# One output store per pair of units in an attention stage: what a change of layout does to the order of the queues

## The chip, the cores and the metric

The kernel runs on one core of a Trainium2 chip. Its time is the device time of one execution in microseconds (us), the median of several. TensorE (PE) multiplies, VectorE (DVE), ScalarE (ACT) and GpSimd (POOL) do the elementwise work, and SyncE (SP) issues nearly all DMAs of this kernel. Each engine works through its own list of instructions in order and waits on semaphores.

## The reference

Eight sequences of 256 tokens with 512 features go through six layers, each with a layer norm ahead and a residual behind: a feed-forward layer with a low-rank update, a masked linear layer, the first one again, a gated feed-forward layer, an attention layer and the gated feed-forward layer again. Nearly two thirds of the time are the attention:

```
q_c = (x Wq_down) Wq_up      128 heads x 4      q_r = x Wq_rope   128 heads x 64
k_c = (x Wkv_down) Wk_up     128 heads x 4      k_r = x Wk_rope   64, shared by the heads
v_c = (x Wkv_down) Wv_up     128 heads x 4
scores = (q_c k_c + q_r k_r) / sqrt(68);  P = softmax(scores);  out = P v_c;  x = x + out Wo
```

A head has only 4 value columns. What the change touches is `P v_c` and the way of its result to HBM.

## The kernel before

Everything is fp32 in and out; products that need it are made of a high and a low half (fp32r), and `P` is kept as two fp16 halves `PH` and `PL`.

**Units.** The attention loop (functions `sync_step`, `pool_step`, `pe_step`, `act_step`, `dve_step`, one for each engine) runs over 256 units. A unit is one pair of heads and one token group of 512 tokens, which is two sequences of 256. Four units (token groups 0 to 3) make up one pair of heads, eight units a turn of the loop (`TURN`, step number `k` from 0 to 7), and there are 32 turns. The loop is software pipelined: in step `k` the PE computes the maxima for unit k-1 (L1242), the rope queries for unit k (L54 to L56 out of `XAH`, `XAL`, `WRH`, `WRL`), and the scores for unit k-3 (L1303, L1304). ACT takes the exponentials and casts them to `PH` (L1318, L1322), POOL makes `PL` (L1164).

**P.V.** In even steps only, the PE multiplies `P` of two units (k-6 and k-5) with the values (L1277): 32 matmuls with 32 weight columns each, that is 8 rounds over the four column groups of the array, into the 128 partitions of the bank half `PVO`. Before the change a column group `j` stands for one head and one sequence of the unit (h = j // 2, b = j % 2). Both units add into the same 32 rows, which are (4 value dimensions) x (4 terms) x (2 units): a value tile carries its 16 numbers in every second column and zeros in the others, and the odd unit's tile is shifted by one column. The 4 terms are three bf16 parts of the value (high, middle, low) and a column of ones, which gives the softmax sum. DVE then copies `PVO` to `OSB` (L1357).

**The values' tiles.** For each pair of units POOL splits 64 values per partition into the three bf16 terms, with four instructions in an odd step (`split_values`: L1188, L1191, L1194, L1197), each waiting for the one ahead. They write `VST` with a step of 8 bf16 elements (16 bytes).

**The stores.** In odd steps SP stores `OSB` to `att` in HBM (L1155): four DMAs, one for each column group, of 32 rows of 1 KB.

**What sets the order on SP.** All of the following are one queue, in this order in each step `k`: copy the high half of the queries of unit k-1 across partitions (L1108, waits for ACT's L1332 of unit k-1); at k = 0 and 4 load the next rope weights (L1114); load the terms of unit k from `exk` and `exq` (L1123, L1125, twice L1130 and L1132, after the scores of unit k-4 are done), which the PE's maxima in step k+1 wait for; write the row of negated maxima of unit k-2 into `X1` (L1136, waits for DVE's L1361 in this step); at k = 4 store settled results (L1027); at k = 6 wait for all stores of `att` of the turn before and load these sums back for the division (L1015, L1020, 512 KB); and in odd steps the four stores (L1155).

**Once in each turn** the sums of four heads are divided by the softmax sum and split again, by DVE (L1034) and POOL (L1038 to L1055), and stored; the output projection reads them after the last turn (`load_ot`, L1005).

Of the kernel before, what the change touches and what calls it, by code (L numbers as in the profile page):

```python
# [5 lines left out]
F32 = mybir.dt.float32  # L6
F32R = mybir.dt.float32r
F16 = mybir.dt.float16
BF16 = mybir.dt.bfloat16
# [5 lines left out]
P = 128  # L15
TOK, D = 2048, 512
NT = TOK // P
G = 4
GT = NT // G
# [18 lines left out]
HD, ROPE = 4, 64  # L38
# [5 lines left out]
NV = 3  # L44
VR = NV * HD
OR = 16
LIFT = math.log(16.0) / SC
NTERM = NV + 1
# [10 lines left out]
def build(nc, x, wT, mwT, maskT, a_er, b_er, coef, scal, bias, ffw, wdown, wqu, wku, wvu, wrope, wo, out):  # L59
    ctx = ExitStack()  # L60
    with ctx:
# [3 lines left out]
        def sbuf(stack, name, shape, dt):  # L65
            return stack.enter_context(nc.sbuf_tensor(name, shape, dt))
# [62 lines left out]
        set_b = ExitStack()  # L129
# [2 lines left out]
        X1 = sbuf(set_b, "X1", [P, G, 2, GW], F32R)  # L132
        OSB = sbuf(set_b, "OSB", [P, 2, S], F32)
        VR = sbuf(set_b, "VR", [P, 2 * GT, 2, HD], F32)
        sbuf(set_b, "b_gap", [P, 448], F32)
        XAH = sbuf(set_b, "XAH", [P, DC, TOK], F32R)
        XAL = sbuf(set_b, "XAL", [P, DC, TOK], F32R)
        K1 = sbuf(set_b, "K1", [P, TOK], F32R)
# [1 line left out]
        X2 = sbuf(set_b, "X2", [P, G, 2, GW], F32R)  # L140
        WRH = sbuf(set_b, "WRH", [P, 2, DC * P], F32R)
        WRL = sbuf(set_b, "WRL", [P, 2, DC * P], F32R)
        NM = sbuf(set_b, "NM", [8, 2, P], F32R)
        WRAW = sbuf(set_b, "WRAW", [P, 2, DC * P], F32)
        VST = sbuf(set_b, "VST", [P, 2, 2 * (64 * GT + 1)], BF16)
        VA = sbuf(set_b, "VA", [P, NT, H * HD], F32)
        PL = sbuf(set_b, "PL", [P, G, 4 * 512], F16)
        MXS = sbuf(set_b, "MXS", [P, 2, 8], F32)
        b_xn = sbuf(set_b, "b_xn", [P, 2, D], F32)
        set_b.close()  # L150

# [566 lines left out]
        def project_pool(pool):  # L718
            pool.wait_ge(sp1["w_loaded"], 16 * 7)
            nc.gpsimd.tensor_scalar(b_wdh[:, :, :], b_wd[:, :].rearrange("p (c n) -> p c n", c=DC), 1.0, 1.0, ALU.mult,  # L720
                                    ALU.mult).then_inc(sp1["wd_high"], 1)
            for n in range(3):
                nc.gpsimd.tensor_scalar(b_uph[n], b_up[n], 1.0, 1.0, ALU.mult, ALU.mult).then_inc(sp1["up_high"], 1)
            inverse_root(pool, sb, 1)
            split_rope(pool, 0, 0, 0, 0)
            pool.wait_ge(m["wr_low"], 1)
            nc.gpsimd.memset(K1[ROPE:96, :].bitcast(F32), 1.0).then_inc(m["ones"], 1)
            pool.wait_ge(m["ones"], 1)
            nc.gpsimd.memset(VST[:, :, :], 0.0).then_inc(m["vst_init"], 1)
            pool.wait_ge(m["vst_init"], 1)  # L730
            for a in range(2):
                for b in range(2):
                    ones = values(a)[:, b, :, :, :, NV]
                    nc.gpsimd.memset(ones, 1.0).then_inc(m["vst_init"], 1)
            for g in range(2, G):
                inverse_root(pool, sb, g)

        def values(a):

            return VST[:, a, :].rearrange("p (g n) -> p g n", g=2)[:, :, 0:64 * GT].rearrange(  # L740
                "p g (t h d e u) -> p g t h d e u", t=GT, h=2, d=HD, e=NTERM)[:, :, :, :, :, :, 0]

        def value_tile(t, n, h):

            at = 64 * GT * (t % 2) + 64 * n + 32 * h
            return VST[:, t // 2, at:at + 32]

        def project_sync(sp):
            sp.wait_ge(sa["stored"], 16 * G)
# [261 lines left out]
        def load_terms(sp, i):  # L1011

            for x in sums_out:
                sp.wait_ge(x, i * (TURN // G * 64))
            sp.sem_inc(m["waited"], 1)  # L1015
            if isinstance(i, int) and i == 1:
                sp.wait_ge(sb["transposed"], NT)
            else:
                sp.wait_ge(o["settled"], i * 16 - 16)
            sp.dma_start(terms[:, :, :],  # L1020
                         att[:, bass.ds(i * 4 - 4, 4)].rearrange("c h d e n -> (h d) c (e n)")
                         ).then_inc(o["terms_in"], 16)
# [81 lines left out]
        def sync_step(sp, i, k):  # L1104
# [44 lines left out]
            if active(i, k, 6) and k % 2 == 1:  # L1149
                sp.wait_ge(m["pv_out"], pairs_of(i, k - 6))  # L1150
                p6, t6 = (i * 2 + (k - 6) // G), (k - 6) % G - 1
                for j in range(4):
                    h, b = j // 2, j % 2
                    parts = att[2 * t6 + b:2 * t6 + b + 3:2, bass.ds(p6 * 2 + h, 1)].rearrange("g a d e n -> (a d e) g n")
                    sp.dma_start(parts, OSB[32 * j:32 * (j + 1), t6 // 2, :]).then_inc(sums_out[t6 // 2], 16)  # L1155

        def pool_step(pool, i, k):
            if active(i, k, 2) and k % 2 == 1:
# [15 lines left out]

        def split_values(pool, i, k):
            a, pair = (k - 3) % G // 2, i * 2 + (k - 3) // G
            raw = VA[:, 2 * GT * a:2 * GT * (a + 1), bass.ds(pair * 8, 8)].rearrange(
                "p (g t) (h d) -> p g t h d", g=2, h=2)
            rest = VR[:, :, :, :].rearrange("p (g t) h d -> p g t h d", g=2)
            done = i * (TURN // 2 * 4) + 2 * (k - 3)  # L1180

            def term(e):
                return values(a)[:, :, :, :, :, e]
# [12 lines left out]
            pool.sem_inc(m["waited"], 1)  # L1196
            nc.gpsimd.tensor_tensor(term(2), rest, term(1), ALU.subtract).then_inc(m["vst"], 1)  # L1197
# [35 lines left out]
        def pe_step(pe, i, k):  # L1233
# [32 lines left out]
            if active(i, k, 5) and k % 2 == 0:  # L1266
                wait_unit(pe, m["p_low"], i, k, 5, 2, 2)
                pe.wait_ge(m["vst"], pairs_of(i, k - 5) * 4)
                if active(i, k, 7):
                    pe.wait_ge(m["pv_out"], pairs_of(i, k - 7))  # L1270
                for u in (k - 6, k - 5):
                    for kt in range(2):
                        for half_p in (PH, PL):
                            for j in range(4):
                                h, b = j // 2, j % 2
                                at = 1024 * b + 512 * kt + S * h
                                last = nc.tensor.matmul(PVO[32 * j:32 * (j + 1), :], value_tile(u % G, 2 * b + kt, h),  # L1277
                                                        half_p[:, u % G, at:at + S],
                                                        start=(u == k - 6 and kt == 0 and half_p is PH),
                                                        stop=(u == k - 5 and kt == 1 and half_p is PL))  # L1280
# [55 lines left out]
        def dve_step(dve, i, k):  # L1336
# [15 lines left out]
            if active(i, k, 5) and k % 2 == 0:  # L1352
                a = (k - 6) % G // 2
                dve.wait_ge(m["pv"], pairs_of(i, k - 5))
                if active(i, k, 9):
                    dve.wait_ge(sums_out[a], i * (TURN // G * 64) + ((k - 10) // G + 1) * 64)
# [107 lines left out]
        with nc.Block() as block:  # L1464
            @block.sync
            def _(sp):
                sp.dma_start(WRAW[:, 0, :], wrope[0]).then_inc(m["wraw_loaded"], 16)
                project_sync(sp)
                sp.wait_ge(m["ones"], 1)
                steps(sp, sync_step)  # L1470
                out_sync(sp)

            @block.gpsimd
            def _(pool):
                project_pool(pool)
                pool.wait_ge(m["vst_init"], 5)
                pool.wait_ge(sp1["v_out"], NT)
                steps(pool, pool_step)
                out_pool(pool)

            @block.vector
            def _(dve):
                project_dve(dve)
                steps(dve, dve_step)
                out_dve(dve)

            @block.scalar
            def _(act):
                project_act(act)
                steps(act, act_step)  # L1490
                out_act(act)

            @block.tensor
            def _(pe):
                project_pe(pe)

                pe.wait_ge(sp1["v_out"], NT)
                pe.wait_ge(sp1["ex_low"], NEX * G)
                pe.wait_ge(sp1["k_low"], G)
                steps(pe, pe_step)  # L1500
                out_pe(pe)
# [55 lines left out]
```

## Time and profile before

| what | value |
|---|---|
| median of three runs | 2752.51 us (2751.08 to 2757.29) |
| profiled execution, its time | 2752.53 us |
| profiled execution, its span | 2750.7 us |
| PE, POOL, ACT, DVE busy | 96%, 62%, 59%, 57% of the span |
| attention loop | about 650 to 2316 us of the span |
| one turn of it | 51.4 us |

The span goes from the first to the last instruction; the time lies 1.8 us above it. An engine's busy share is an average over stages of different kinds: for this change the attention loop counts, and the short stretch behind it in which the last sums go to HBM, come back, are divided, and go out and back again before the output projection can end.

### The profile page before, as it was taken

The numbers are of one execution on the slowest core, as the hardware profiler recorded it, in microseconds if no ns is written. First come the engines' busy times: TensorE is split into PE (matmuls) and PEld (weight loads), VectorE is DVE, ScalarE is ACT, GpSimd is POOL, SyncE is SP. The second block draws the span as 40 slices with busy tenths as digits, with TensorE's granted clock in tenths as the row PEclk, the third lists the DMA queues.
The fourth block names the chain that finished last, engine by engine and source line by source line (L and its number), as shares of the span: only waits on it lengthen the run. The fifth ranks groups of instructions, "written<-read, shape, count | busy, mean of one in ns | idle before, by whom it ended". The sixth has DMA issues, their size and how long they took to land.

```text
span 2750.7 us, 55382 instructions
## 1 busy us (share of the span) xinstructions
PE 2643.9 (96%) x16052; PEld 2134.8 (78%) x16052; DVE 1570.1 (57%) x2757; ACT 1612.8 (59%) x1984; POOL 1693.9 (62%) x1455
## 2 busy tenths in 40 slices
PE   7999999988999999999999999999999997899999
PEld 5878888866877778777777777777787775788887
DVE  7772223165767767777767767767776772322222
ACT  3331222165888888888888888888888884121221
POOL 2442000012899999999999999999999995620000
PEclk9999999998999999999999999999999998999999
DMA  3212000044333433333333334334334336510000
GB/s 134 58 52 71 16 15 15 1 176 159 88 87 93 98 87 95 96 91 94 92 91 96 90 91 96 90 91 98 89 93 95 91 90 196 168 32 11 15 16 16
DMA packets 128841, 224.97 MB, mean 82 GB/s; under 512 B 31121, under 2 KB 57745, under 8 KB 128146
## 3 DMA queue, kind: packets, MB, share of 16 engines
q1 hardware_dynamic: 126674, 220.07, 30.3%
q10 hardware_dynamic: 2112, 4.19, 0.4%
q8 instruction: 31, 0.51, 0.1%
q14 instruction: 24, 0.20, 0.0%
HBM read 103.55 MB, written 52.43 MB: 57 GB/s over the span
## 4 chain that ended last, share of the span: by engine, by line
PE 41%; SPq 24%; issue 6%; DMA 5%; POOL 1%; ACT 1%; DVE 1%; ACTq 0%; POOLq 0%; DVEq 0%
PE psum L54 9%; PE psum L55 8%; PE psum L56 8%; SPq L1155 5%; PE psum L1242 4%; PE psum L1304 4%; PE psum L1303 4%; DMA X<-exq 4%; SPq L1130 3%; SPq L1136 3%; SPq L1132 3%; SPq L1125 3%; PE psum L1277 3%; SPq L1108 2%; SPq L1123 2%
## 5 line engine op out<-in xcount | busy, mean ns | idle before, releaser
L1164 POOL TENSOR_TENSOR PL<-PB,PH 128x1024 f16<-128x1024 f32 x512 | 1088.7, 2146 | 56.7 <-ACT PH L1322 53.7
L1342 DVE TENSOR_REDUCE MXS<-psum 128x2 f32<-128x512 f32 x1024 | 656.8, 682 | 50.3 <-PE psum L1242 27.7
L1322 ACT CAST PH<-PB 128x1024 f16<-128x1024 f32 x512 | 535.9, 1047 | 44.0
L1318 ACT ACTIVATE PB<-psum 128x1024 f32<-128x1024 f32 x512 | 523.6, 1023 | 20.3 <-POOL PL L1164 12.4
L54 PE MATMUL psum<-XAH,WRH 128*128 128x512 f32 x1024 | 410.1, 400 | 1.0 <-ACT VA L907 0.7
L1303 PE MATMUL psum<-X,K 89*128 89x512 f32 x1024 | 406.2, 397 | 1.6 <-DMA X<-X 1.0
L1304 PE MATMUL psum<-X,K 128*128 128x512 f32 x1024 | 407.7, 398 | 0.0
L55 PE MATMUL psum<-XAH,WRL 128*128 128x512 f32 x1024 | 403.9, 394 | 0.0
L56 PE MATMUL psum<-XAL,WRH 128*128 128x512 f32 x1024 | 403.3, 394 | 0.0
L1242 PE MATMUL psum<-K,X 72*128 72x256 f32 x2048 | 352.3, 294 | 29.7 <-DMA X<-exq 24.7
L1242 PEld LDWEIGHTS psum<-K,X 72*128 72x128 f32 x2048 | 292.8, 190 | 84.6 <-issue 41.3
L495 ACT ACTIVATE SG<-psum 128x512 f32<-128x512 f32 x88 | 52.6, 598 | 513.7 <-PE psum L56 513.7
L345 POOL TENSOR_TENSOR rstd<-veps,minus_half 128x4 f32<-128x4 f32 x24 | 26.0, 1082 | 532.3 <-DVE veps L332 512.3
L515 DVE TENSOR_TENSOR HF<-psum,SG 128x512 f32<-128x512 f32 x88 | 60.9, 692 | 481.1 <-ACT SG L495 481.1
L1331 ACT CAST X<-psum 64x512 fp32r<-64x512 f32 x256 | 148.6, 580 | 257.8 <-PE psum L56 257.8
L1370 DVE TENSOR_TENSOR X<-psum,X 64x512 fp32r<-64x512 f32 x256 | 173.0, 676 | 186.5 <-ACT X L1331 186.5
L54 PE MATMUL psum<-XTH,WH 128*128 128x512 f32 x704 | 274.6, 390 | 3.2 <-DVE XTL L382 3.2
L56 PE MATMUL psum<-XTL,WH 128*128 128x512 f32 x704 | 274.6, 390 | 0.0
L55 PE MATMUL psum<-XTH,WL 128*128 128x512 f32 x704 | 274.6, 390 | 0.0
L1303 PEld LDWEIGHTS psum<-X,K 89*128 89x128 f32 x1024 | 195.2, 191 | 46.6 <-issue 2.4
L1304 PEld LDWEIGHTS psum<-X,K 128*128 128x128 f32 x1024 | 194.9, 190 | 45.5
L56 PEld LDWEIGHTS psum<-XAL,WRH 128*128 128x128 f32 x1024 | 193.0, 189 | 44.4
(135 smaller groups left out, 4258.9 us busy)
## 6 DMA issues: line engine op xcount, KB each, us to landing
X<-X SPq DMA_DIRECT2D x256, 256.0 KB, 2.9
RAW<-in_ffw SPq DMA_DIRECT2D x44, 384.0 KB, 3.1
WRAW<-in_wrope SPq DMA_DIRECT2D x64, 256.0 KB, 3.1
att<-OSB SPq DMA_DIRECT2D x512, 32.0 KB, 1.9
b_xn<-att SPq DMA_DIRECT2D x32, 512.0 KB, 5.5
exq<-X SPq DMA_DIRECT2D x16, 512.0 KB, 4.3
exk<-X SPq DMA_DIRECT2D x16, 512.0 KB, 3.7
K<-exk SPq DMA_DIRECT2D x256, 32.0 KB
```

What stands on the lines that cost most here:

```text
L54: nc.tensor.matmul(out, hi_w, hi_x, start=first, stop=False)
L55: nc.tensor.matmul(out, lo_w, hi_x, start=False, stop=False)
L56: return nc.tensor.matmul(out, hi_w, lo_x, start=False, stop=last)
L1164: nc.gpsimd.tensor_tensor(PL[:, k % G, half_at], PB[:, b, :], PH[:, k % G, half_at], ALU.subtract).then_inc(m["p_low"], 1)
L1242: last = nc.tensor.matmul(MX[j % 2][:, S * q:S * (q + 1)], X1[0:HI_ROWS, t1, h, S * b + P * q:S * b + P * (q + 1)], K1[0:HI_ROWS, GW * t1 ...
L1303: nc.tensor.matmul(both, K1[0:KROW + 1, ks], X1[0:KROW + 1, t3, :, qs], start=True, stop=False)
L1304: last = nc.tensor.matmul(both, K2[:, ks], X2[:, t3, :, qs], start=False, stop=True)
L1318: nc.scalar.activation(PB[:, b, :], ST[b], ACT.Exp, scale=SC).then_inc(m["exps"], 1)
L1322: nc.scalar.copy(PH[:, slot, 1024 * b:1024 * (b + 1)], PB[:, b, :]).then_inc(m["p_high"], 1)
L1331: nc.scalar.copy(X1[0:ROPE, tg, 0, :], QR[0:ROPE, :]).then_inc(m["q_high1"], 1)
L1342: nc.vector.tensor_reduce(MXS[:, (k - 1) % 2, 2 * j:2 * j + 2], MX[j % 2].rearrange("p (q n) -> p q n", q=2), AXX, ALU.max).then_inc(m["ma ...
L1370: nc.vector.tensor_tensor(X2[0:ROPE, tg, 0, :], QR[0:ROPE, :], X1[0:ROPE, tg, 0, :], ALU.subtract)
```

## The change

The column groups get another meaning: `j` now stands for one unit and one sequence (u = k-6 + j // 2, b = j % 2), and both heads add into the same 32 rows, (2 heads) x (4 dimensions) x (4 terms). A value tile of head 0 has its 16 numbers in columns 0 to 15 and zeros behind, one of head 1 has zeros ahead and its numbers in columns 16 to 31. With that, the 128 rows of `OSB` lie as they are in `att` (sequence, head, dimension, term), and one DMA of 128 rows replaces four of 32. The semaphores count 16 for a pair of units in place of 64. `VST` gets another shape (3072 bytes for each partition in place of 2056, and a step of 4 elements, 8 bytes, where POOL writes); `MXS` and `NM` move into a gap to make room. One memset of ones replaces four, once in the program.

```diff
-        VST = sbuf(set_b, "VST", [P, 2, 2 * (64 * GT + 1)], BF16)
+        VST = sbuf(set_b, "VST", [P, NT, 2, 3 * OR], BF16)
...
-        def values(a):
-            return VST[:, a, :].rearrange("p (g n) -> p g n", g=2)[:, :, 0:64 * GT].rearrange(
-                "p g (t h d e u) -> p g t h d e u", t=GT, h=2, d=HD, e=NTERM)[:, :, :, :, :, :, 0]
-        def value_tile(t, n, h):
-            at = 64 * GT * (t % 2) + 64 * n + 32 * h
-            return VST[:, t // 2, at:at + 32]
+        def values(t0, t1):
+            return VST[:, t0:t1, :, 0:OR].rearrange("p t h (d e) -> p t h d e", e=NTERM)
+        def value_tile(n, h):
+            block = VST[:, n, :, :].rearrange("p h c -> p (h c)")
+            return block[:, 32 * h:32 * (h + 1)]
...
-                sp.wait_ge(x, i * (TURN // G * 64))
+                sp.wait_ge(x, i * (TURN // G * 16))
...
-                for j in range(4):
-                    h, b = j // 2, j % 2
-                    parts = att[2 * t6 + b:2 * t6 + b + 3:2, bass.ds(p6 * 2 + h, 1)].rearrange("g a d e n -> (a d e) g n")
-                    sp.dma_start(parts, OSB[32 * j:32 * (j + 1), t6 // 2, :]).then_inc(sums_out[t6 // 2], 16)
+                sp.dma_start(att[2 * t6:2 * t6 + 4, bass.ds(p6 * 2, 2)].rearrange("c h d e n -> c (h d e) n"),
+                             OSB[:, t6 // 2, :]).then_inc(sums_out[t6 // 2], 16)
...
-                for u in (k - 6, k - 5):
-                    for kt in range(2):
-                        for half_p in (PH, PL):
+                for kt in range(2):
+                    for half_p in (PH, PL):
+                        for h in range(2):
                             for j in range(4):
-                                h, b = j // 2, j % 2
+                                u, b = k - 6 + j // 2, j % 2
...
-                                last = nc.tensor.matmul(PVO[32 * j:32 * (j + 1), :], value_tile(u % G, 2 * b + kt, h),
+                                last = nc.tensor.matmul(PVO[32 * j:32 * (j + 1), :],
+                                                        value_tile(u % G * GT + 2 * b + kt, h),
```

## Rows read from the trace of the kernel before

**Rows 1.** The page: span, then each engine's busy us, share and instructions.

```profile
span 2750.7 us, 55382 instructions
PE 2643.9 (96%) x16052; PEld 2134.8 (78%) x16052; DVE 1570.1 (57%) x2757; ACT 1612.8 (59%) x1984; POOL 1693.9 (62%) x1455
```

**Rows 2.** Window: PE, PEld, DVE, ACT, POOL busy us (x), PE clock, DMA share, GB/s.

```profile
800.00:1200.00 400.00, 393.74 (x2821) 317.84 (x2810) 283.00 (x498) 323.94 (x373) 368.81 (x319) 1.00 0.38 92
...
sum 1200.00, PE 1179.65 PEld 950.89 DVE 850.42 ACT 973.50 POOL 1105.65; mean PE 393.22 PEld 316.96 DVE 283.47 ACT 324.50 POOL 368.55
```

**Rows 3.** Waits of the PE, 690 to 2290 us: waited for, us, times, longest.

```profile
PE psum L1242 <- DMA X<-exq: 24.7, 28, 1.3
...
PE psum L1303 <- DMA X<-X: 1.0, 1, 1.0
PE psum L1277 <- POOL PL L1164: 0.5, 1, 0.5
```

**Rows 4.** PE in order of time: start, us, line, shape, count, [idle before <- releaser].

```profile
1175.96 0.64 PE L1242 MATMUL psum<-K,X 72*128 72x256 f32 x4
...
1181.70 0.64 PE L1242 MATMUL psum<-K,X 72*128 72x256 f32 x4
...
1188.56 0.64 PE L1242 MATMUL psum<-K,X 72*128 72x256 f32 x4
...
1201.14 0.64 PE L1242 MATMUL psum<-K,X 72*128 72x256 f32 x4
...
1207.85 0.73 PE L1242 MATMUL psum<-K,X 72*128 72x256 f32 x4 [0.84 <-DMA X<-exq]
```

**Rows 5.** SP's queue in order of time, steps 3 and 5 to 7 of a turn.

```profile
1175.50 0.53 SPq L1108 DMA_DIRECT2D X<-X  x1
...
1178.56 0.28 SPq L1132 DMA_DIRECT2D X<-exq  x1
...
1192.79 2.91 SPq L1155 DMA_DIRECT2D att<-OSB  x4
1195.83 0.54 SPq L1108 DMA_DIRECT2D X<-X  x1
...
1199.22 0.73 SPq L1136 DMA_DIRECT2D X<-NM  x1
1200.39 0.66 SPq L1020 DMA_DIRECT2D b_xn<-att  x1
1201.16 0.53 SPq L1108 DMA_DIRECT2D X<-X  x1
...
1204.37 0.28 SPq L1132 DMA_DIRECT2D X<-exq  x1
```

**Rows 6.** ACT, then DVE, in order of time: what SP's L1108 and L1136 wait for.

```profile
1174.89 0.59 ACT L1332 CAST X<-psum 64x512 fp32r<-64x512 f32 x1
...
1193.22 0.59 ACT L1332 CAST X<-psum 64x512 fp32r<-64x512 f32 x1
...
1200.07 0.58 ACT L1332 CAST X<-psum 64x512 fp32r<-64x512 f32 x1
1197.76 0.27 DVE L1361 TENSOR_SCALAR NM<-psum 8x128 fp32r<-8x128 f32 x1
```

**Rows 7.** Chain of waits, 1200 to 1240 us: start, us, what.

```profile
1204.37 3.37 DMA X<-exq
```

**Rows 8.** DMA issues of the page: KB each, us to landing; then busy by slice, 1199 to 1209.

```profile
X<-X SPq DMA_DIRECT2D x256, 256.0 KB, 2.9
att<-OSB SPq DMA_DIRECT2D x512, 32.0 KB, 1.9
b_xn<-att SPq DMA_DIRECT2D x32, 512.0 KB, 5.5
DMA  1001000000098997996999999795300040031031
```

**Rows 9.** SP's lines: duration ns min/median/max, first and last start.

```profile
L1155 SPq DMA_DIRECT2D att<-OSB x512: 556/592/3186, 692.2 to 2318.0; - x171
...
L1020 SPq MOVE b_xn<-att x29: 38/38/38, 789.0 to 2228.3; - x29
```

**Rows 10.** Groups by line and form: busy us, mean ns, idle before.

```profile
L1277 PE MATMUL psum<-PH,VST 128*32 128x256 f16 x2048 | 122.2, 276 | 5.9 <-POOL PL L1164 5.2
L1188 POOL CAST VST<-VA 128x64 bf16 x116 | 54.9, 474 | 0.0
L1191 POOL TENSOR_TENSOR VR<-VA,VST 128x64 f32<-128x64 bf16 x116 | 41.1, 354 | 21.9 <-POOL VST L1188 21.9
L1194 POOL CAST VST<-VR 128x64 bf16<-128x64 f32 x128 | 60.6, 474 | 21.7 <-POOL VR L1191 21.7
L1197 POOL TENSOR_TENSOR VST<-VR,VST 128x64 bf16<-128x64 f32 x128 | 62.9, 491 | 23.1 <-POOL VST L1194 23.1
```

**Rows 11.** Waits of POOL, 800 to 2200 us.

```profile
POOL VR L1191 <- POOL VST L1188: 20.6, 109, 0.2
POOL VST L1197 <- POOL VST L1194: 19.6, 109, 0.2
POOL VST L1194 <- POOL VR L1191: 18.3, 109, 0.2
...
POOL b_xn L1050 <- POOL b_xn L1046: 5.3, 27, 0.2
```

**Rows 12.** Chain of waits behind the loop, 2313 to 2346 us.

```profile
2314.47 1.02 PE psum L1277 x32
...
2315.51 0.44 DVE OSB L1357
...
2315.97 0.56 SPq L1155
...
2317.97 6.85 DMA att<-OSB
...
2324.89 8.26 DMA b_xn<-att
```

**Rows 13.** Windows behind the loop, columns as in rows 2.

```profile
2320.00:2330.00 10.00, 5.89 (x26) 4.53 (x25) 0.00 (x0) 0.00 (x0) 0.00 (x0) 0.89 1.04 370
```

**Rows 14.** Waits of the PE behind the loop, whole span.

```profile
PE psum L54 <- DMA OT<-att_n: 18.7, 1, 18.7
```

More of the change, by code:

```diff
@@ L134, in build @@
         VR = sbuf(set_b, "VR", [P, 2 * GT, 2, HD], F32)
-        sbuf(set_b, "b_gap", [P, 448], F32)
+        MXS = sbuf(set_b, "MXS", [P, 2, 8], F32)
+        NM = sbuf(set_b, "NM", [8, 2, P], F32R)
+        sbuf(set_b, "b_gap", [P, 176], F32)
         XAH = sbuf(set_b, "XAH", [P, DC, TOK], F32R)
@@ L142, in build @@
         WRL = sbuf(set_b, "WRL", [P, 2, DC * P], F32R)
-        NM = sbuf(set_b, "NM", [8, 2, P], F32R)
         WRAW = sbuf(set_b, "WRAW", [P, 2, DC * P], F32)
-        VST = sbuf(set_b, "VST", [P, 2, 2 * (64 * GT + 1)], BF16)
+        VST = sbuf(set_b, "VST", [P, NT, 2, 3 * OR], BF16)
         VA = sbuf(set_b, "VA", [P, NT, H * HD], F32)
         PL = sbuf(set_b, "PL", [P, G, 4 * 512], F16)
-        MXS = sbuf(set_b, "MXS", [P, 2, 8], F32)
         b_xn = sbuf(set_b, "b_xn", [P, 2, D], F32)
@@ L728, in project_pool @@
             pool.wait_ge(m["ones"], 1)
-            nc.gpsimd.memset(VST[:, :, :], 0.0).then_inc(m["vst_init"], 1)
+            nc.gpsimd.memset(VST[:, :, :, :], 0.0).then_inc(m["vst_init"], 1)
             pool.wait_ge(m["vst_init"], 1)
[L731 to L734, printed above, removed]
+            nc.gpsimd.memset(values(0, NT)[:, :, :, :, NV], 1.0).then_inc(m["vst_init"], 1)
             for g in range(2, G):
                 inverse_root(pool, sb, g)
-        def values(a):
-            return VST[:, a, :].rearrange("p (g n) -> p g n", g=2)[:, :, 0:64 * GT].rearrange(
-                "p g (t h d e u) -> p g t h d e u", t=GT, h=2, d=HD, e=NTERM)[:, :, :, :, :, :, 0]
-        def value_tile(t, n, h):
-            at = 64 * GT * (t % 2) + 64 * n + 32 * h
-            return VST[:, t // 2, at:at + 32]
+        def values(t0, t1):
[3 more added lines that the diff above has]
+            return block[:, 32 * h:32 * (h + 1)]
         def project_sync(sp):
@@ L1176, in split_values @@
             a, pair = (k - 3) % G // 2, i * 2 + (k - 3) // G
-            raw = VA[:, 2 * GT * a:2 * GT * (a + 1), bass.ds(pair * 8, 8)].rearrange(
-                "p (g t) (h d) -> p g t h d", g=2, h=2)
-            rest = VR[:, :, :, :].rearrange("p (g t) h d -> p g t h d", g=2)
+            raw = VA[:, 2 * GT * a:2 * GT * (a + 1), bass.ds(pair * 8, 8)].rearrange("p t (h d) -> p t h d", h=2)
+            rest = VR[:, :, :, :]
             done = i * (TURN // 2 * 4) + 2 * (k - 3)
             def term(e):
-                return values(a)[:, :, :, :, :, e]
+                return values(2 * GT * a, 2 * GT * (a + 1))[:, :, :, :, e]
             if active(i, k, 7):
@@ L1270, in pe_step @@
                     pe.wait_ge(m["pv_out"], pairs_of(i, k - 7))
-                for u in (k - 6, k - 5):
-                    for kt in range(2):
-                        for half_p in (PH, PL):
+                for kt in range(2):
+                    for half_p in (PH, PL):
+                        for h in range(2):
                             for j in range(4):
-                                h, b = j // 2, j % 2
+                                u, b = k - 6 + j // 2, j % 2
                                 at = 1024 * b + 512 * kt + S * h
-                                last = nc.tensor.matmul(PVO[32 * j:32 * (j + 1), :], value_tile(u % G, 2 * b + kt, h),
+                                last = nc.tensor.matmul(PVO[32 * j:32 * (j + 1), :],
+                                                        value_tile(u % G * GT + 2 * b + kt, h),
                                                         half_p[:, u % G, at:at + S],
-                                                        start=(u == k - 6 and kt == 0 and half_p is PH),
-                                                        stop=(u == k - 5 and kt == 1 and half_p is PL))
+                                                        start=(kt == 0 and half_p is PH and h == 0),
+                                                        stop=(kt == 1 and half_p is PL and h == 1))
                 last.then_inc(m["pv"], 1)
@@ L1355, in dve_step @@
                 if active(i, k, 9):
-                    dve.wait_ge(sums_out[a], i * (TURN // G * 64) + ((k - 10) // G + 1) * 64)
+                    dve.wait_ge(sums_out[a], i * (TURN // G * 16) + ((k - 10) // G + 1) * 16)
                 nc.vector.tensor_copy(OSB[:, a, :], PVO).then_inc(m["pv_out"], 1)
@@ L1475, in _ @@
                 project_pool(pool)
-                pool.wait_ge(m["vst_init"], 5)
+                pool.wait_ge(m["vst_init"], 2)
                 pool.wait_ge(sp1["v_out"], NT)
```

## The prediction, made before the changed kernel was run

> **What bounds the kernel now.** I read the page first: the PE is busy 96% of the span and no other engine over 62% [rows 1]. So a change pays only where the PE stands still. The windows of the attention loop come next: of each 400 us the PE is busy 393.2 at full clock (1.00), POOL 368.6, ACT 324.5, DVE 283.5 [rows 2]. A turn is 51.4 us (the register move ahead of L1020, once a turn, runs from 789.0 to 2228.3 in 29 pieces: 1439.3 / 28, in [rows 9]), so the PE idles 6.8 / 400 x 51.4 = 0.87 us in each. The table of the PE's waits says on what: 24.7 us in 28 waits, 0.88 each and 1.3 at most, of L1242 for the loads of `exq`; all its other waits in the loop are some 2 us together [rows 3]. That is one stall in nearly every turn, and it is the whole of what can be won in the loop.
>
> Where in the turn it sits is read from the PE in order of time [rows 4]: steps 3 and 4 take 5.74 and 6.86 us (without and with P.V), and 0.84 us of standing still comes behind step 7, ahead of the maxima that need unit 7's loads. Why these are late is read from SP's queue [rows 5] against what it waits for [rows 6]. In step 3 SP starts L1108 at 1175.50, the moment ACT's L1332 ends (1174.89 + 0.59): SP is waiting, not behind. Its last `exq` load goes out at 1178.56, 2.60 us into the PE's step. In step 7 the same load goes out at 1204.37, 3.23 us into the step, and takes 3.37 us to land [rows 7]. Both delays come from step 6. There L1108 starts at 1195.83, though ACT was done at 1193.81: the four stores of step 5 held the queue from 1192.79 to 1195.70. So step 6 runs late, its L1136 starts at 1199.22 though DVE's row was there at 1198.03, and L1020, the 512 KB load of the sums, goes out at 1200.39, right ahead of step 7's loads. The slices of the DMA engines from 1199 to 1209 us show them at 9 tenths from about 1201.7 to 1205.5 [rows 8]: step 7's loads stand behind these 512 KB and the 256 KB of L1108.
>
> **The change part by part.**
>
> *Stores (SP).* Four issues become one in each odd step. Before, the four take 2.91 us; one takes 0.59 [rows 9]. The new one has 128 rows of 1 KB; the same line's 32 rows bound its issue from below (0.56), L1020's 512 such rows from above (0.66 in [rows 5]). I take 0.62. SP gets back 2.3 us in each odd step, 9.2 us a turn. In most steps this is worth nothing, as SP only waits longer for ACT or for the PE's scores. In step 6 it counts: L1108 can start when ACT is done, 1193.8 in place of 1195.8; L1136 then starts when DVE is done, 1198.0 in place of 1199.2; so L1020 goes out 1.2 us earlier. L1108 of step 7 starts at 1200.65 (ACT's end) in place of 1201.16, 0.5 us earlier, and as in step 3 the last `exq` load follows at 2.60 us into the step, 1203.74, 0.63 us earlier. How much earlier it lands lies between 0.5 us (only its own issue moves) and more than 1.2 us (what stands ahead of it in the DMA engines moves by 1.2, and landing falls back toward the 1.9 us of a small transfer in [rows 8]). The stall needs 0.88. I take the upper end, since the 512 KB are what fills the engines in that stretch: the stall goes, 28 x 0.88 = 24.7 us. Of these I count 24, for the first and the longest (1.3).
>
> *What is late next.* The PE with no stall needs 393.2 / 400 x 51.4 = 50.5 us a turn. POOL needs 368.6 / 400 x 51.4 = 47.4 us of work and, in the four splits and in L1050, waits for itself: 63.8 us in 1400, 2.3 us a turn [rows 11]. That is 49.7, so the PE still binds, by 0.8 us.
>
> *The stored bytes.* 128 KB at once in place of four times 32. Landing is between the 1.9 us of 32 KB and the 2.9 us of L1108's 256 KB. DVE needs it 25 us later. The wait ahead of L1020 comes 5 us behind the issue of step 5: covered. If that cover were gone, it would be 1 us a turn.
>
> *P.V (PE).* 32 matmuls of 256 columns and 32 weight loads before and after, the same four column groups in the same rotation, 276 ns each [rows 10], overlapped to 1.02 us for the 32 [rows 12]. Zero. An order of heads inside the halves could cost or give something only if two column groups clashed, of which there is no sign in the order j = 0 to 3 that stays. Bounds: 5% of the 1.02 us either way, for 128 pairs, 6.5 us; I take 0, where the rows stand.
>
> *The splits (POOL).* Four instructions for each pair, the same 64 elements; only the step in `VST` changes, from one even step of 16 bytes to 4 elements at 8 bytes and a jump. Today the three that write `VST` take 474, 474 and 491 ns, the one that writes plain memory 354 [rows 10]. L1188 reads rows of 8 and L1194 plain memory, for the same 474, so a broken run alone costs nothing on the reading side. Bounds for each: 137 ns less (491 to 354, plain) and 137 ns more. I take 0. While POOL does not bind, neither moves the time. The Trainium skill ("GPSIMD Engine Reference", section on performance pitfalls for Q7 kernels) says that reading SBUF with a step over 8 bytes costs about 2.9 cycles an element in place of 1.9. By that rule L1191 and L1197, which read `VST`, get cheaper, and the sum stays as it is; no row of before has a step of 8 bytes to compare.
>
> *Behind the loop.* The last pair's sums are on the path that ends the kernel [rows 12]: copy at 2315.51, four issues from 2315.97 to the last at 2317.97, 6.85 us until it lands, then the load (8.26). One store goes out at 2315.97, 2.0 us earlier. Bounds: 0, if landing is set by the 4 MB that ACT's queue loads beside it (the DMA engines are full, 1.04, from 2320 to 2330 in [rows 13]); 2.0 + 6.85 - 1.9 = 6.9 if it lands as fast as elsewhere. I take 2.0; the PE waits 18.7 us there [rows 14], so all of it is on the path. The Trainium skill ("DMA: Bandwidth & Descriptors", section "Anatomy of one DMA") gives a DMA a fixed 2 us and its bytes at 436 GB/s on top: an estimate by it is 0.2 us more for 128 KB than for 32, and 1.8 us in place of 2.0; the row's 6.85 shows that contention, not this, sets it here.
>
> *Others.* Three memsets fewer once, in a stretch where POOL waits: zero. `MXS` and `NM` elsewhere: zero. The stall of 1.0 us for L1108's copy [rows 3] lies in the last turn behind three stores; a 3.4 us wait for POOL follows, which would absorb it: zero.
>
> Sum: 24 + 2 = 26 us off the profiled execution's 2752.53 (span 2750.7), which is the median within 0.02: **2726.5 us**.
>
> **Rivals.**
>
> *A, half of it.* Only the issue moves the landing: 0.5 of the 0.88 us go, 14 us, and 2 behind the loop: 2736.5. For it: the engines are full with the same bytes in the same stretch. Against it: L1020 moves by 1.2 us, twice as far as the loads.
>
> *B, hidden anyway.* The stall is one of bandwidth: 512 + 256 KB and the new store's 128 KB meet the loads wherever SP puts them, and it stays at 0.88: 2750.5, no change. Against it: in step 3, with L1108's 256 KB just ahead and a queue on time, no stall.
>
> *C, slower: POOL becomes the bound.* Place: the 16 splits of a turn. Price: x ns on each. POOL's 49.7 + 16x passes the PE's 50.5 at x = 50 ns, passes today's 51.4 at x = 106. At the bound of 137, the turn is 51.9, 0.5 x 32 = 16 us more, less 2 behind the loop: 2766.5. For it: writing with a step already costs 120 to 137 ns over plain memory, and the new pattern has a jump after every 4 elements. Against it: the step is half as wide.
>
> **How the numbers follow.** The forecast (2722 to 2733) gets 0.58, A 0.20, B 0.12, C 0.10. What can be told from no change is 0.2%, 5.5 us. Forecast and A are faster, B is the same, C slower: 0.78, 0.12, 0.10. The range takes in the forecast's bounds (below: 4 to 5 us more behind the loop) and A with its spread: 2720 to 2744.
>
> **What would show it.** SP's L1155 once per odd step, 0.56 to 0.66 us, x128. L1108 of step 6 right behind ACT's L1332, and L1020 within 0.3 us behind the end of L1136, which starts with DVE's row. The PE's wait for `exq` under 4 us in all, the turn 50.5 to 50.6 us. The PE's wait for `OT` near 16.7. POOL's splits within 50 ns of 474, 354, 474 and 491. Wrong if the wait for `exq` stays with L1020 earlier (B), if the PE waits for POOL or ACT in every turn (C), or if the 32 matmuls of L1277 no longer take 1.02 us.

## The result, and the profile after

The changed kernel takes 2718.3 us (median of four runs, 2717.6 to 2718.5), the kernel before 2753.3 in the same comparison: ratio 0.9871, 95% interval 0.9854 to 0.9888. That is 35 us off, where 26 were forecast, and 1.7 us below the stated range. (Absolute times of the experiments come from three later comparisons, in which the kernel before has 2749.2, 2753.4 and 2753.8 us; the ratios are each to the kernel before of the same comparison.)

The page of the kernel after: span, busy times, and two groups of its fifth part.

```profile
span 2716.4 us, 54299 instructions
...
PE 2634.3 (97%) x16052; PEld 2138.6 (79%) x16052; DVE 1572.8 (58%) x2757; ACT 1610.6 (59%) x1984; POOL 1647.0 (61%) x1452
...
L1298 PE MATMUL psum<-X,K 128*128 128x512 f32 x1024 | 407.8, 398 | 0.0
...
L1235 PE MATMUL psum<-K,X 72*128 72x256 f32 x2048 | 348.9, 293 | 3.9 <-ACT X L1326 3.8
```

The first matmuls of a step (L1235, L1242 before) idled 29.7 us on the page before, 24.7 of it for `exq` [rows 3]; now 3.9, of which none for `exq`. The windows of the loop, columns as in [rows 2]:

```profile
800.00:1200.00 400.00, 400.00 (x2874) 325.26 (x2873) 290.04 (x510) 332.98 (x384) 365.74 (x328) 1.00 0.38 95
...
sum 1200.00, PE 1200.00 PEld 975.85 DVE 870.43 ACT 996.40 POOL 1097.49; mean PE 400.00 PEld 325.28 DVE 290.14 ACT 332.13 POOL 365.83
```

The PE no longer stands still at all in these 1200 us. POOL's share fell too (368.6 to 365.8), though each window now holds more turns: its work has become less. The turn is (2192.8 - 786.9) / 28 = 50.21 us, from the same register move as in [rows 9]:

```profile
L1148 SPq DMA_DIRECT2D att<-OSB x128: 543/622/2280, 691.9 to 2279.8; - x128
...
L1016 SPq DMA_DIRECT2D b_xn<-att x32: 633/670/688, 736.4 to 2289.2; - x32
...
L1016 SPq MOVE b_xn<-att x29: 38/38/38, 786.9 to 2192.8; - x29
```

SP's queue after, steps 6 and 7 of a turn, answering [rows 5] (L1104 is L1108 before, L1128 is L1132, L1132 is L1136, L1016 is L1020):

```profile
1183.40 0.52 SPq L1104 DMA_DIRECT2D X<-X  x1
...
1187.59 0.70 SPq L1132 DMA_DIRECT2D X<-NM  x1
1188.73 0.67 SPq L1016 DMA_DIRECT2D b_xn<-att  x1
1190.22 0.52 SPq L1104 DMA_DIRECT2D X<-X  x1
...
1193.24 0.28 SPq L1128 DMA_DIRECT2D X<-exq  x1
```

and what it waits for, and the PE's steps (ACT, DVE and PE in order of time):

```profile
1182.79 0.58 ACT L1326 CAST X<-psum 64x512 fp32r<-64x512 f32 x1
...
1189.61 0.59 ACT L1326 CAST X<-psum 64x512 fp32r<-64x512 f32 x1
...
1187.29 0.27 DVE L1355 TENSOR_SCALAR NM<-psum 8x128 fp32r<-8x128 f32 x1
...
1190.68 0.64 PE L1235 MATMUL psum<-K,X 72*128 72x256 f32 x4
...
1196.40 0.64 PE L1235 MATMUL psum<-K,X 72*128 72x256 f32 x4
```

In step 6 L1104 starts 0.03 us after ACT ends (1183.37), and L1132 0.03 after DVE (1187.56). The 512 KB go out 1.95 us ahead of the PE's step 7 (1190.68); before it was 0.75 (1200.39 against 1201.14). The last `exq` load follows 2.56 us into the step, before 3.23. Step 7 takes 5.72 us.

POOL's splits, by line and form, answering [rows 10]:

```profile
L1184 POOL TENSOR_TENSOR VR<-VA,VST x128: 323/327/333, 648.0 to 2257.2; 128x64 f32<-128x64 bf16 x116, 128x64 f32<-128x64 f32 x12
...
L1190 POOL TENSOR_TENSOR VST<-VR,VST 128x64 bf16<-128x64 f32 x128 | 44.3, 346 | 23.0 <-POOL VST L1187 23.0
...
L1187 POOL CAST VST<-VR 128x64 bf16<-128x64 f32 x128 | 42.9, 335 | 21.6 <-POOL VR L1184 21.6
```

491 became 346, 474 became 335 (and 339 for the first), 354 became 327: about 0.45 us less for each pair. Behind the loop, from the chain of waits, answering [rows 12]:

```profile
2278.31 1.02 PE psum L1270 x32
2279.35 0.43 DVE OSB L1351
2279.80 9.35 DMA att<-OSB
...
2289.22 8.43 DMA b_xn<-att
...
2306.23 11.70 DMA XTL<-att_n
```

The 32 matmuls of P.V still take 1.02 us. The store is out 2 us earlier after the copy, and lands later: 2289.15 - 2278.31 = 10.84 us behind the start of the last P.V, where before it was 10.35.

**A table of steps.** The most telling view is one made by hand: from the PE in order of time, the distance between the first L1242 (L1235) of one step and of the next, averaged over 30 turns, in us. "End" goes from the first matmul of the last P.V to the end of the span. (The expectations below count it from the last matmuls of that P.V, which gives 0.6 us less: 437.5 for the kernel after.) Each row is one profiled execution; all kernels of the experiments are in it.

```
kernel          k4     k5     k6     k7     k0     k1     k2     k3     turn   end
before          6.864  5.724  6.890  6.732  6.904  5.745  6.804  5.720  51.38  436.3
after           6.855  5.720  6.809  5.721  6.862  5.720  6.801  5.721  50.21  438.1
old_one_store   6.862  5.727  7.012  5.725  6.869  5.725  6.851  5.725  50.50  439.2
new_four        6.866  5.721  6.788  5.741  6.867  5.719  6.793  5.718  50.21  436.1
four_at_5       6.866  5.720  6.796  5.719  6.868  5.717  6.795  5.716  50.20  435.9
four_at_1       6.873  5.711  6.793  5.739  6.874  5.714  6.793  5.721  50.22  436.2
slow_four       6.856  5.718  6.807  6.820  6.941  5.732  6.799  5.724  51.40  436.4
slow_at_5       6.857  5.718  6.805  6.555  6.892  5.718  6.796  5.719  51.06  436.2
slow_at_1       6.861  5.716  6.808  5.736  6.883  5.719  6.810  5.721  50.25  436.7
pool_more       6.862  5.721  7.130  5.718  6.871  5.717  6.904  5.724  50.65  439.3
small_terms     6.872  5.730  6.887  5.724  7.625  5.817  6.798  5.723  51.18  433.2
x_after_store   6.860  5.725  6.790  5.725  6.859  5.725  6.789  5.723  50.20  436.3
five_x_store    6.856  5.718  6.805  5.726  6.860  5.720  6.803  5.719  50.21  435.9
five_x_terms    6.857  5.720  6.809  5.743  6.862  5.722  6.802  5.718  50.23  436.1
```

Before against after, 1.01 of the 1.17 us a turn lie in step 7, the rest in steps 6 (0.08), 0 (0.04) and 1 (0.03). Over the whole loop the last P.V starts 36.2 us earlier (2314.47 against 2278.31) and the end of the kernel takes 1.8 us longer.

### The profile page after: what moved, and what is told of

Its sections match the earlier page's. It is cut to its first block, busy times and chain, and to the rows that moved or that the text cites. A ratio compares the mean times of both kernels' runs of the same rounds, so it can differ in the third digit from the quotient of the medians.

```text
span 2716.4 us, 54299 instructions
## 1 busy us (share of the span) xinstructions
PE 2634.3 (97%) x16052; PEld 2138.6 (79%) x16052; DVE 1572.8 (58%) x2757; ACT 1610.6 (59%) x1984; POOL 1647.0 (61%) x1452
## 4 chain that ended last, share of the span: by engine, by line
PE 73%; DMA 2%; ACT 1%; POOL 1%; DVE 1%; issue 1%; SPq 0%; ACTq 0%; POOLq 0%; DVEq 0%
PE psum L54 14%; PE psum L55 13%; PE psum L56 13%; PE psum L1235 9%; PE psum L1298 9%; PE psum L1297 9%; PE psum L1270 5%; PE psum L1279 1%; POOL PL L1158 1%; DMA exq<-X 1%; DMA XTL<-att_n 0%; DMA att<-OSB 0%; DMA b_xn<-att 0%; PE psum L360 0%; PE psum L942 0%
## 5 line engine op out<-in xcount | busy, mean ns | idle before, releaser
L1235 PE MATMUL psum<-K,X 72*128 72x256 f32 x2048 | 348.9, 293 | 3.9 <-ACT X L1326 3.8
L1235 PEld LDWEIGHTS psum<-K,X 72*128 72x128 f32 x2048 | 296.3, 190 | 47.2 <-ACT X L1326 5.6
```

Source lines behind the costliest of these rows:

```text
L1235: last = nc.tensor.matmul(MX[j % 2][:, S * q:S * (q + 1)], X1[0:HI_ROWS, t1, h, S * b + P * q:S * b + P * (q + 1)], K1[0:HI_ROWS, GW * t1 ...
```

## The experiments

Theory Q said that SP's queue, held by the issue of four stores, was the whole effect in the loop. Rival L said that it was the layout, which made POOL's splits shorter.

**The old layout with one store.** The four stores become the new one, nothing else.

```diff
-                for j in range(4):
-                    ...
-                    sp.dma_start(parts, OSB[32 * j:32 * (j + 1), t6 // 2, :]).then_inc(sums_out[t6 // 2], 16)
+                sp.dma_start(att[2 * t6:2 * t6 + 4, bass.ds(p6 * 2, 2)].rearrange("c h d e n -> c (h d e) n"),
+                             OSB[:, t6 // 2, :]).then_inc(sums_out[t6 // 2], 16)
```

> The kernel before with its layout of values and column groups kept, and one DMA of 128 rows in place of the four of 32 (the rows of att come out in another order than the division reads them, so the output is not the reference's). Theory Q, SP's queue: the three issues less are the whole effect in the loop, so 2716 to 2722 us, no wait of the PE for exq, a turn of 50.2 us. Rival L, the layout: POOL's splits went from 474, 354, 474 and 491 to some 335 ns and that is what freed the PE; then this one stays at 2745 to 2753 us. If both have a share it lands between, and the PE's step 6 (6.89 us before, 6.81 after) keeps the part that is POOL's.

Measured: 2725.25 us, ratio 0.9906 (0.9889 to 0.9923). No wait for `exq` and step 7 at 5.73, as Q has it, but step 6 at 7.01, longer than before. Both have a share. From before, the queue alone is worth 0.88 us a turn (51.38 to 50.50), the layout on top of it 0.29 (to 50.21). The waits of this kernel, 800 to 2200 us, say what step 6 waits for:

```profile
ACT PB L1316 <- POOL PL L1162: 17.9, 56, 0.5
...
PE psum L1275 <- POOL PL L1162: 1.8, 9, 0.2
```

ACT waits twice in each turn for POOL; before, the same wait of ACT was 7.2 us in 27 times, in the kernel after it is gone from this view. What the PE loses by it stands at one place. Set matmul by matmul against the kernel after (mean of 30 turns), step 6 of old_one_store runs level up to the first matmul of P.V, which comes 0.21 us later, and stays 0.21 us behind to its end. The PE's waits show hardly any of it (1.8 us), since delays under 0.16 us show as no idle time (see below, on the price of a stall).

**The new layout with four stores.** The changed kernel, its store cut by sequence:

```diff
-                sp.dma_start(att[2 * t6:2 * t6 + 4, bass.ds(p6 * 2, 2)].rearrange("c h d e n -> c (h d e) n"),
-                             OSB[:, t6 // 2, :]).then_inc(sums_out[t6 // 2], 16)
+                for j in range(4):
+                    parts = att[2 * t6 + j:2 * t6 + j + 1, bass.ds(p6 * 2, 2)].rearrange("c h d e n -> (c h d e) n")
+                    sp.dma_start(parts, OSB[32 * j:32 * (j + 1), t6 // 2, :]).then_inc(sums_out[t6 // 2], 16)
```

> The changed kernel with its layout kept and the store cut into four DMAs of 32 rows, counted as before. Theory Q: back to 2746 to 2753 us, the PE waits for exq in nearly every turn for 0.8 to 0.9 us, step 7 at 6.7 us. Rival L: 2716 to 2722 us with the splits at their new 335 ns.

Measured: 2715.86 us, ratio 0.9871 (0.9855 to 0.9888), the same as with one store, where Q forecast the whole loss back. As a theory of the number of issues Q has fallen here. The line of the store shows why (source view: duration ns min/median/max):

```profile
L1150 SPq DMA_DIRECT2D att<-OSB x512: 314/327/1977, 695.3 to 2284.3; - x171
```

Against 592 ns in [rows 9]: the same 32 rows of 1 KB, in a plain order of rows in HBM, are issued in 327 ns, and four of them hold the queue for 1.87 us in place of 2.91.

```profile
1198.27 1.87 SPq L1150 DMA_DIRECT2D att<-OSB  x4
```

One microsecond less in an odd step was enough, just: the PE waits once for `exq` (0.4 us), and step 7 is 0.02 us longer than with one store.

**Four stores in step 5, or in step 1, only.** As above, with `for j in range(4 if k == 5 else 1)`, and with `k == 1`; the three more DMAs count on a semaphore of their own, which the readers wait for.

> The changed kernel with the store cut into four DMAs in step 5 of each turn only, one store in steps 1, 3 and 7. Theory Q says that only what stands ahead of step 6 counts, as it delays L1016, the load of the sums, and through it step 7's loads: nearly all of the 30 us of step 7 come back, 2742 to 2750 us. Rival T, SP's total load: a quarter of the extra issues gives a quarter of the loss, 2725 to 2729 us.

> The changed kernel with the store cut into four DMAs in step 1 of each turn only. Theory Q: SP has caught up by the next ACT wait, 2716 to 2720 us, no wait for exq. Rival T: a quarter of the loss, 2725 to 2729 us.

Measured: 2715.87 us (0.9880, 0.9863 to 0.9896) and 2719.05 us (0.9883, 0.9866 to 0.9899), turns of 50.20 and 50.22. Q had forecast 2742 to 2750 us for the first and missed, for the reason just given. The two tell nothing of the place, since four plain stores in every odd step already cost nothing.

**Four stores in the old order of rows.** The new layout, and the old expression for the rows of `att`, so that the issue takes 592 ns again:

```diff
-                    parts = att[2 * t6 + j:2 * t6 + j + 1, bass.ds(p6 * 2, 2)].rearrange("c h d e n -> (c h d e) n")
+                    h, b = j // 2, j % 2
+                    parts = att[2 * t6 + b:2 * t6 + b + 3:2, bass.ds(p6 * 2 + h, 1)].rearrange("g a d e n -> (a d e) g n")
```

> The changed kernel's layout with four DMAs of 32 rows that take the rows of att in the old, interleaved order (two sequences at a time; the rows land where the division doesn't look for them, so the output is not the reference's). Same count of DMAs and same bytes as the four plain ones, whose issue took 0.33 us each; the old pattern took 0.59. Theory Q2, the issue time of the four stores is what matters and the count is not: they take 2.9 us again in place of 1.87, the wait for exq comes back, step 7 goes from 5.74 to 6.7 us, the turn to 51.1 to 51.3, and since POOL's splits stay short the time is 2738 to 2746 us. Rival C, what mattered was not SP but the layout as a whole: 2714 to 2722 us.

Measured: 2750.98 us, ratio 0.9992 (0.9982 to 1.0002), no change against before. The source view, then the PE's waits:

```profile
L1151 SPq DMA_DIRECT2D att<-OSB x512: 556/592/2103, 692.2 to 2315.9; - x171
```

```profile
PE psum L1237 <- DMA X<-exq: 27.2, 28, 1.8
```

So with the same layout, the same count and the same bytes, 0.27 us more for each issue brings the stall back. Two things follow. The gain of the loop stands on the issue time of the stores. And POOL's shorter splits are worth nothing as long as SP binds: step 6 is at its short 6.81, and steps 7 and 0 take what was won there (6.82 in place of 6.73), turn 51.40 against 51.38. My expectation, which gave POOL's part a value of its own, was 5 us too low.

**The same in one step only.**

> The changed kernel with four DMAs in the old, interleaved order in step 5 of each turn only (output not the reference's), one plain DMA of 128 rows in steps 1, 3 and 7. Theory Q2 with its place: the delay of step 6 alone counts, so as with all four steps slow, step 7 at 6.4 to 6.7 us and 2734 to 2746 us. Rival T, SP's total load: a quarter of that loss or none, 2714 to 2724 us.

> As slow_at_5, but the four DMAs in the old order stand in step 1 (output not the reference's). Theory Q2 with its place: step 1 is followed by steps in which SP has time to catch up before step 7's loads, so step 7 stays at 5.72 us, the turn at 50.2, 2715 to 2722 us. Rival T, SP's total load in a turn: the same loss as slow_at_5, 0.85 us a turn, 2740 to 2748 us.

Measured: 2744.77 us (0.9965, 0.9953 to 0.9977) with step 5 slow, 2719.02 us (0.9876, 0.9859 to 0.9892) with step 1 slow. The same load on SP, and 26 us between them: the place decides. Steps 7 are 6.56 and 5.74 us. What is held up ahead of step 6 delays the load of the sums and then step 7's loads; behind step 1 SP has time to catch up. 0.83 us of the 1.10 us that slow_four loses in step 7 come from step 5 alone; the rest comes with the other steps' load.

**One more operation on POOL.** The changed kernel and, ahead of each pair's last split,

```diff
+            nc.gpsimd.tensor_tensor(SPARE[:, :], VA[:, 0, 0:112], VA[:, 1, 0:112], ALU.subtract).then_inc(spare_done, 1)
```

> The changed kernel with one more POOL operation in each pair's splits, 112 elements of fp32 into a spare tile, estimated at 0.42 us from 354 ns for 64 and 736 for 256 elements; that is about what the four splits got shorter (474, 354, 474 and 491 ns to 339, 328, 334 and 347, 445 ns in sum). Theory L2: POOL's share of the gain is given back, and in the same place: step 6 from 6.81 to 7.0 us, the turn from 50.21 to 50.5, 2724 to 2728 us as with the old layout and one store. Rival: POOL has slack in the mean (49.7 us of a turn before) and the 7 us between the old layout with one store and the changed kernel come from the chip's spread: 2716 to 2720 us, step 6 unchanged.

Measured: 2733.05 us, ratio 0.9923 (0.9901 to 0.9944). Step 6 is 7.13, the turn 50.65; the operation took 426 ns, and the PE now waits for POOL itself:

```profile
PE psum L1273 <- POOL PL L1160: 11.0, 29, 3.5
```

L2 is right in kind and in place: here too the whole delay of step 6, 0.32 us against the kernel after, stands ahead of the first matmul of P.V. The price was 5 us above what I gave. The rival, that POOL's slack in the mean covers it, is out: 0.43 us a pair, 1.7 us a turn, costs 0.44 us a turn.

**A quarter of the sums loaded.** The kernel before, with

```diff
-            sp.dma_start(terms[:, :, :],
-                         att[:, bass.ds(i * 4 - 4, 4)].rearrange("c h d e n -> (h d) c (e n)")
+            sp.dma_start(terms[:, 0, :].rearrange("p (a n) -> p a n", a=1),
+                         att[:, bass.ds(i * 4 - 4, 4), :, 0].rearrange("c h d n -> (h d) c n")
```

> The kernel before, with only the first term (128 KB of 512) loaded for the division in step 6, so that the result of the attention is wrong. SP issues the same DMAs at the same places. Theory Q3, the late loads of step 7 are late because they stand behind 512 KB: landing falls from 3.4 to some 2 us, which is more than the 1.0 us of the stall, so step 7 goes to 5.72 and the time to 2720 to 2728 us. Rival: only SP's lateness counts, the bytes do not: 2745 to 2752 us, step 7 at 6.7.

Measured: 2745.29 us, ratio 0.9971 (0.9961 to 0.9981). Step 7 is at 5.72, as Q3 said, so the stall stood there because of the 512 KB. But step 0 went from 6.90 to 7.63 us, and the time forecast by Q3 (2720 to 2728 us) was missed by 17 us; the time lies in the range of the rival, though not for the rival's reason. The PE's waits, and SP's (800 to 2200 us):

```profile
PE psum L1242 <- DMA X<-exq: 18.0, 28, 0.8
```

```profile
SPq L1108 <- ACT X L1332: 25.6, 27, 1.1
```

SP waits 25.6 us in 1400, hardly 1 us a turn (31.1 us in the kernel before), so it is itself near its limit, and the lateness that the bytes no longer turned into a stall in step 7 came out one step later. After the change the same two waits are

```profile
SPq L1104 <- ACT X L1326: 205.1, 205, 1.8
SPq L1132 <- DVE NM L1355: 61.3, 108, 0.9
```

which is 9.6 us of slack a turn. Taken with slow_four and new_four, the bytes choose the step of the stall, and SP's queue decides whether there is one.

**ACT's loads behind the loop.** ACT loads 4 MB of `x_mid` right after the last P.V. Three kernels hold them back, the first being the changed kernel with

```diff
             act.wait_ge(m["pv"], UNITS // 2)
+            for x in sums_out:
+                act.wait_ge(x, TURNS * (TURN // G * 16))
```

> The changed kernel, with ACT's four loads of x_mid (4 MB) held back until the last store of att has landed. Theory X: the last store took 9.35 us to land, as its 128 rows share the DMA engines with these 4 MB; alone it takes 2 to 3 us, the load of the sums stays near 8 us, and the stretch from the last P.V to the end goes from 437.5 to 431 to 433 us: 2711 to 2715 us. Rival: the 4 MB are needed soon after, the wait goes over to them or to the loads of OT, and the time stays at 2716 to 2720 us.

> The same hold of ACT's loads, in the kernel with four plain stores of 32 rows in step 5. With nothing beside them the four should land by 1.3 us (three more issues of 0.33 us, less the shorter landing) behind one: no better than x_after_store, 431 to 434 us behind the last P.V, 2711 to 2716 us. If the four kept their advantage of 2 us with the 4 MB out of the way, it would not have been the sharing that made the one store slow.

> Four plain stores in step 5, and ACT's loads of x_mid held back until the load of the sums has landed as well. Theory X: store at 2 us, load of the sums at 5.1 in place of 8, the division and its store undisturbed; the 4 MB then meet the loads of OT, whose 10 to 12 us grow by some 3. Behind the last P.V 428 to 434 us, 2708 to 2715 us in all. Rival: the meeting with OT costs all that was won, 2716 to 2722 us.

Measured: 2717.7 us (0.9869, 0.9853 to 0.9886), 2718.5 us (0.9869, 0.9852 to 0.9885) and 2715.4 us (0.9858, 0.9842 to 0.9875). The chains of waits, first x_after_store, then five_x_terms:

```profile
2280.67 3.28 DMA att<-OSB
...
2284.03 8.54 DMA b_xn<-att
...
2296.70 6.44 DMA att_n<-b_xn
...
2305.44 11.47 DMA XTL<-att_n
```

```profile
2284.35 1.56 DMA att<-OSB
...
2285.99 5.51 DMA b_xn<-att
...
2295.64 6.89 DMA att_n<-b_xn
...
2304.90 12.55 DMA XTL<-att_n
```

The store lands in 3.28 and 1.56 us in place of 9.35, so its slowness was the sharing with the 4 MB. But these are then in the way of the store of the quotients (2.15 us before the hold, 6.4 to 6.9 with it). Of some 6 us won at the store, 4.3 are lost there. None of the three reached its forecast of the time (2717.7 for at most 2715, 2718.5 for at most 2716, 2715.4 for at most 2715), and none of the intervals lies apart from that of the changed kernel, so there is no version that can be shown to beat it.

In the traces a part arrives all the same: from the start of the last P.V until `XTL` has landed it is 37.7, 37.3 and 35.9 us in the three, 39.6 in the kernel after. The end of five_x_terms is no earlier for its 35.9, because of the clock. Behind the wait for `XTL` the PE, after it had stood still for 15 to 19 us and had started again, gets stretches of 3.4 us at a granted clock of 0.5, the lower of its two levels (1.2 GHz in place of 2.4). The first line is such a stretch in the kernel after; then come the first 40 us behind the wait in four_at_1, in the kernel after and in old_one_store (columns as in [rows 2]):

```profile
2345.10:2348.50 3.40, 3.40 (x10) 2.66 (x9) 0.00 (x0) 0.00 (x0) 2.82 (x3) 0.50 0.56 187
```

```profile
2321.00:2361.00 40.00, 37.58 (x171) 30.87 (x172) 12.94 (x25) 8.90 (x13) 27.68 (x21) 1.00 0.41 133
```

```profile
2318.00:2358.00 40.00, 37.65 (x165) 30.82 (x166) 14.27 (x26) 8.29 (x12) 27.48 (x21) 0.96 0.43 133
```

```profile
2326.20:2366.20 40.00, 37.63 (x158) 30.59 (x159) 12.90 (x23) 7.68 (x11) 25.27 (x20) 0.91 0.40 125
```

From the landing of `XTL` to the end of the span it is 396.9 to 397.1 us with no such stretch (four_at_1, slow_at_5, slow_at_1, small_terms), 398.3 to 398.6 with one (before, after, new_four, four_at_5, slow_four, x_after_store, five_x_store) and 400.1 with two (old_one_store, pool_more, five_x_terms). So 1.6 us each, and up to 3 us in the column "end" that no kernel of this set can be said to cause: after and four_at_1 do the same work behind the loop and differ by one stretch.

## Why the prediction missed

**Right, with their numbers.** The place of the stall and its cause in SP's queue. The release points of steps 6 and 7: L1108 on ACT's end, L1136 on DVE's, the last `exq` load at 2.56 us into step 7 (said: 2.60), L1020 1.2 us earlier (measured against step 7's start: 1.20). P.V unchanged. The wait for `exq` gone. What the forecast called its sum, an end to the stall with POOL left as it was, is nearly what old_one_store is: 24 us off by the medians, 26 by the ratio, where 26 were forecast. That nearness is luck: in the trace it is 27 us of gain in the loop and 2.9 of loss behind it.

**Right in number by luck: the issue of 128 rows,** 622 ns where 0.62 was said. Neither bound stood on a like pattern. The lower one, 0.56, is of 32 interleaved rows, and 32 rows in plain order take 0.33 (new_four). The upper one took the load of the sums for 512 rows of 1 KB; by its expression in the kernel it is 128 pieces of 4 KB.

**The step that failed: the splits on POOL, at 0.** Two parts of it were wrong. I took the durations as unchanged, from the finding that the reading side's pattern cost nothing, and they fell by 26 to 144 ns. And I held that they don't matter while POOL's mean (49.7 us) is under the PE's (50.5). POOL's work is not spread evenly over the steps. In the kernel before (mean of 30 turns) it is idle for 0.14 us in step 4, where the splits of the rope weights (1.9 us) and the last part of the division (0.7) come on top of `PL`, and for 0.5 to 0.7 us in all the others but step 6 (0.3). With the values' splits of step 5 behind that, `PL` starts 1.59 us after ACT's `PH` is there, where it starts after 0.1 to 1.0 in the other steps. The PE's P.V in step 6 needs this `PL`. The row for it was in the waits of the whole span before, which I did not weigh:

```profile
ACT PB L1318 <- POOL PL L1164: 12.4, 34, 1.8
```

34 waits, about one in a turn. When SP's stall goes, POOL has 0.9 us less in each turn to work off its backlog, `PL` starts 1.73 us behind `PH`, and step 6 grows from 6.89 to 7.01 (old_one_store). This was the answer to "what is late next". The shorter splits took it away again (1.21 us behind `PH` in the kernel after): 0.29 us a turn, 9 us.

On the splits, the Trainium skill ("GPSIMD Engine Reference", performance pitfalls for Q7 kernels) had the reads with a step over 8 bytes dearer; the trace agrees in direction: L1191, which reads `VST` with a step and writes without one, went from 354 to 327 ns. The larger fall, 474 to 335 ns, is in casts that only write with it. Step (16 to 8 bytes) and form (one even step, then runs of 4) changed together, and no run here parts the two.

**Mis-sized: the price of a stall.** I took 0.88 us, the idle time of the PE's waits. The table of steps says 1.01 for step 7. The 28 stalls before have steps longer by their idle time plus 0.16 us each. A 512-column matmul is drawn 0.398 us long, while its successor starts 0.235 us after it; the view counts idle time only from the drawn end, so each stall hides 0.16 us, and a delay below that shows no idle at all. 28 x 0.16 is 4.5 us. The small delays of steps 6, 0 and 1 before (0.15 us a turn in sum, another 4.5 us) were below it too.

**Wrong in sign: behind the loop.** 2 us of gain were forecast, and a wait for `OT` of 16.7 us; it is a loss of 1.8, and the wait went from 18.7 to 19.4. Until the store has landed: 0.5 of it (10.84 against 10.35 us after the last P.V began). One DMA of 128 rows landed 9.2 to 9.4 us after its issue in the five kernels that have it beside the 4 MB (after, old_one_store, four_at_1, slow_at_1, pool_more), four of 32 rows 5.6 to 7.2 us after the last issue. The bound 0 of the prediction was not the lower end: it had no case in which one larger store lands later than the last of four small ones. The estimate by the Trainium skill beside it (fixed 2 us, and the bytes) comes from a section that measured DMAs issued by GpSimd, and these go out from SP; with the 4 MB held back the one store took 3.3 us, with them 9.35.

The rest of the loss is the load of `XTL`, 11.70 against 10.23 us, and it does not come from the one large store. It takes 9.9 to 10.3 us in the kernels with four stores in every odd step (before, new_four, slow_four, small_terms) and 11.7 to 11.9 in all the others with the 4 MB in place, also in four_at_5 and slow_at_5, whose last store is four DMAs of 32 rows. Why is open.

**The sum of before against after.** Loop 36.2, end -1.8: 34.4 us, which is the difference of the spans. The 36.2 are 27 for SP's queue and 9 for POOL in the order of old_one_store, the queue first. In the other order, slow_four, the layout alone is worth nothing and the queue the whole: the 9 us need both. Rival A (half of it) and B (a stall of bandwidth) are out. B had a core: small_terms shows that the 512 KB put the stall into step 7. Rival C had the right engine and the wrong sign: POOL did come to matter, by getting faster.

## What to carry to other kernels

An engine under the bottleneck's mean may still set the time in one step of a turn: lay out its work by step, and look for any wait on it that comes once in a turn, before costing a change on it at nothing. Read a stall's price as the difference in length between a step with and one without it, not as idle time, where the instructions are pipelined. And where a DMA queue is late, what counts is the microseconds of issue ahead of the load that is waited for, with their place, not the number of DMAs.

## What the runs showed of the hardware

- The issue time of a DMA on SP follows its pattern more than its size. 32 rows of 1 KB took 592 ns with the rows interleaved over two sequences in HBM, 327 ns in plain order, and 128 rows in plain order 622 ns; 128 pieces of 4 KB (the load of the sums) 629 to 670.
- GpSimd wrote 64 bf16 elements in 474 ns with a step of 16 bytes and in 335 ns with a step of 8 bytes in runs of 4. Reading in rows of 8 cost nothing (474 and 474, then 339 and 335).
- TensorE, at work again after a wait of 15 to 19 us, got none, one or two stretches of 3.4 us at a granted clock of 0.5, in kernels with the same work there; each made the end 1.6 us longer.
- A DMA of 128 rows landed 9.3 us after its issue beside 4 MB from ACT's queue, and 3.3 us with these held until it had landed. Four of 32 rows took 1.6 us after the last issue with the loads held.
